# The convolution tile of a fused scan phase: loaded into a staging pair and copied by ACT

**Profile.** The page is one execution under the profiler, slowest core; times in us unless marked ns, Lnnn a source line. Parts: engine busy times, 40 slices in busy tenths (PEclk is TensorE's granted clock), DMA queues, the critical chain, the costliest instruction groups (busy, mean ns, idle before and its releaser), DMA issues. The chain is left out here.

```text
span 9694.8 us, 269037 instructions
## 1 busy us (share of the span) xinstructions
PE 7406.0 (76%) x117190; PEld 3844.0 (40%) x117190; DVE 7587.4 (78%) x6601; ACT 3990.7 (41%) x2886; POOL 1031.1 (11%) x1557
## 2 busy tenths in 40 slices
PE   8868885888888888555577677767779488888887
PEld 4553332333333333111244344434446245555554
DVE  7647776999999999799688788868852577777773
ACT  4410002444444444233345445535532455555553
POOL 0001110000000000000011111111100022222222
PEclk9979997999999999766689889979989799999999
DMA  9769997788788797666699788878979489989998
GB/s 325 243 188 350 350 316 172 222 208 242 219 223 230 210 240 219 167 179 178 155 253 255 201 242 252 251 195 253 257 182 236 86 164 173 170 166 169 170 174 130
DMA packets 1445059, 2087.96 MB, mean 215 GB/s; under 512 B 720966, under 2 KB 1091084, under 8 KB 1366924
## 3 DMA queue, kind: packets, MB, share of 16 engines
q1 hardware_dynamic: 1227404, 1534.59, 61.5%
q0 software_dynamic: 165632, 512.34, 20.6%
q10 hardware_dynamic: 51712, 37.76, 1.3%
HBM read 1390.67 MB, written 693.64 MB: 215 GB/s over the span
## 5 line engine op out<-in xcount | busy, mean ns | idle before, releaser
L700 PE MATMUL ve_ps<-ve_S,held_w_dir 128*128 128x512 f32 x2048 | 1147.9, 644 | 495.1 <-DVE ve_S L686 495.1
L1147 PE MATMUL sd_ps_d<-sd_tile,sd_diag 32*32 32x510 f32 (+1 forms) x27648 | 1077.2, 656 | 512.3 <-DMA sd_tile<-x 491.8
L675 DVE TENSOR_TENSOR_SCAN ve_S<-ve_gate,ve_xn 128x1024 f32<-128x1024 f32 x512 | 1145.5, 2279 | 73.8 <-DMA ve_gate<-gates 45.9
L1032 DVE TENSOR_TENSOR_SCAN sd_S<-sd_gate,sd_xn 128x2048 f32<-128x2048 f32 x256 | 1131.6, 4420 | 56.7 <-PE sd_ps L1105 46.9
L681 DVE TENSOR_TENSOR_SCAN ve_M<-ve_gate,ve_S 128x1024 f32<-128x1024 f32 x512 | 1145.4, 2279 | 2.9 <-DVE ve_S L678 2.8
L1036 DVE TENSOR_TENSOR_SCAN sd_M<-sd_gate,sd_S 128x2048 f32<-128x2048 f32 x256 | 1132.8, 4425 | 8.8
L701 PE MATMUL ve_ps<-ve_M,held_w_neg 128*128 128x512 f32 x2048 | 1114.9, 628 | 0.0
L1605 PE MATMUL ga_ps<-ga_rows,ga_w_att 32*32 32x512 f32 x28672 | 1019.8, 618 | 114.2 <-DMA ga_rows<-maps 88.1
L784 ACT ACTIVATE ve_img<-ve_ps 128x1024 f32<-128x1024 f32 x256 | 492.2, 1923 | 1327.7 <-PE ve_ps L701 1327.7
L1147 PEld LDWEIGHTS sd_ps_d<-sd_tile,sd_diag 32*32 32x32 f32 x27648 | 567.9, 107 | 954.1 <-issue 768.2
L700 PEld LDWEIGHTS ve_ps<-ve_S,held_w_dir 128*128 128x128 f32 x2048 | 393.8, 202 | 1114.4 <-issue 610.7
(11 more groups left out here) (192 smaller groups left out, 10381.4 us busy)
## 6 DMA issues: line engine op xcount, KB each, us to landing
ve_gate<-gates SPq DMA_DIRECT2D x518, 512.0 KB, 5.6
sp_xin<-x SPq DMA_DIRECT2D x128, 1024.0 KB
iv_xin<-x SPq DMA_DIRECT2D x128, 1024.0 KB, 12.7
x<-iv_xin POOLq DMA_DIRECT2D x128, 1024.0 KB, 8.7
ve_img<-x SPq DMA_DIRECT2D x64, 2048.0 KB
pb<-ve_img SPq DMA_DIRECT2D x64, 2048.0 KB
sd_x_in<-x SPq DMA_DIRECT2D x512, 256.0 KB, 5.1
sd_pb_in<-pb SPq DMA_DIRECT2D x512, 256.0 KB, 9.0
```

Of the source, the lines that this page charges most:

```text
L675: dve.tensor_tensor_scan(flat(S[:, d, :], r), flat(gate[d], r), flat(xn, r), 0.0, ALU.mult, ALU.add).then_inc(step, 1)
L700: nc.tensor.matmul(out, w_pos[:, first + d, :], S[:, d, e], start=(d == 0 and extra is None), stop=False)
L1032: dve.tensor_tensor_scan(order(S[:, d, :], d), order(g, d), order(xs, d), 0.0, ALU.mult, ALU.add).then_inc(step, 1)
L1147: last = nc.tensor.matmul(ps_d[C * j:C * j + C, q, :].rearrange("p (r w) -> p r w", w=W)[:, :, c0:c1], diag[C * q:C * q + C, 3 * dy + dx, ...
```

**Starting point.**

| what | value |
|---|---|
| time, median of 3 runs | 9681.6 us (9674.34 to 9689.42) |
| the profiled execution's own time | 9696.44 us |
| its span in the trace | 9694.8 us |
| mean granted clock of TensorE | 0.887 |
| busy over the span: PE, DVE, ACT, POOL | 76%, 78%, 41%, 11% |
| the three phases with taps (first to last tap matmul) | 4746.1 to 7128.3 us |
| DVE busy, 4746 to 5490 us (one such phase) | 643.43 of 744 us |
| PE busy, ACT busy there | 570.72 us, 375.21 us |
| granted clock, DMA share, GB/s there | 0.91, 0.89, 248 |

**Task.**

```python
x = x + L0(_gn(x))      # spectral mixing of the lowest 32 x 32 modes
x = x + L1(_gn(x))      # four directional scans: s = gate * s + x, then relu,
                        # then a 1x1 convolution of the four and relu
x = x + L2(_gn(x))      # depthwise 3x3, zero padding, one kernel per image and
                        # channel, computed from the image's mean by a small MLP
x = x + L3(_gn(x))      # 2x2 gate, 1x1 convolution of 64 channels, 7x7 attention

# L2
pooled = x.mean(axis=(2, 3))
kernels = (relu(pooled @ w1 + b1) @ w2 + b2).reshape(b, NK, 3, 3)
out = lax.conv_general_dilated(xg, wgt, window_strides=(1, 1), padding=[(1, 1), (1, 1)],
                               feature_group_count=b * NK, ...)
```

**Modification.** The tile gets pad columns (264 wide, the image in columns 4 to 259). The rows are loaded into one of two staging buffers, two steps ahead of use, and after the load of `pb` rather than before it. ACT copies a staging buffer into the tile (`place`), when PE is through with the tile's last contents, just ahead of `unload`. DVE writes the mean into the two pad columns once per image, and the mean rows at top and bottom go to the staging buffer. All taps read 256 columns; the small edge matmuls, their tile and the two DVE operations of `kernels_phase` that made it are gone.

```diff
-            tile, out = sb("tile", [P, RD + 2, W]), sb("out", [P, 2, Q, 512])
-            diag, edge = sb("diag", [P, TAPS, C]), sb("edge", [P, 2, 2])
+            tile, out = sb("tile", [P, RD + 2, PITCH]), sb("out", [P, 2, Q, 512])
+            staged = sb("staged", [P, 2, RD + 2, W])
+            diag = sb("diag", [P, TAPS, C])
...
+        d_full = [sem(f"d_full{i}") for i in range(2)]
...
                 def load_rows(n):
                     b, k = dw["b0"] + n // ND, n % ND
-                    if n >= 1:
-                        sp.wait_ge(conved, n)
+                    if n >= 2:
+                        sp.wait_ge(placed, n - 1)
                     for q in range(Q):
...
-                        sp.dma_start(tile[C * q:C * q + C, r0:r1, :], src).then_inc(d_full, 16)
+                        sp.dma_start(staged[C * q:C * q + C, n % 2, r0:r1, :], src).then_inc(d_full[n % 2], 16)
...
                 load_x(1)
+                if dw is not None:
+                    load_rows(1)
                 for n in range(STEPS):
...
-                    if dw is not None and n + 1 < STEPS:
-                        load_rows(n + 1)
                     if n + 1 < STEPS:
                         load_pb(n + 1)
+                    if dw is not None and n + 2 < STEPS:
+                        load_rows(n + 2)
...
+                def place(n):
+                    act.wait_ge(d_full[n % 2], 64 * (n // 2 + 1))
+                    act.wait_ge(prepared, n + 1)
+                    if n >= 1:
+                        act.wait_ge(conved, n)
+                    act.activation(tile[:, :, COL:COL + W], staged[:, n % 2, :, :], ACT.Copy).then_inc(placed, 1)
+
...
                 act.wait_ge(signed, 2)
+                if dw is not None:
+                    place(0)
                 normalise(0)
                 normalise(1)
                 for n in range(STEPS):
...
                     if dw is not None:
+                        if n + 1 < STEPS:
+                            place(n + 1)
                         unload(n)
...
                     if k == 0:
...
-                        dve.tensor_copy(edge[:, :, :], dw["edge"][:, e, 0:3:2].unsqueeze(1).to_broadcast([P, 2, 2]))
-                        dve.tensor_copy(tile[0:C, 0, :], m[0:C, :].to_broadcast([C, W])).then_inc(prepared, 1)
+                        dve.tensor_copy(tile[:, :, COL - 1:COL + W + 1:W + 1], m.unsqueeze(2).to_broadcast([P, RD + 2, 2]))
+                        if n >= 2:
+                            dve.wait_ge(placed, n - 1)
+                        dve.tensor_copy(staged[0:C, n % 2, 0, :], m[0:C, :].to_broadcast([C, W])).then_inc(prepared, 1)
...
                 def taps(n, t0, t1, start):
                     if t0 == 0:
-                        wait_alone(pe, d_full, 64 * n + 64, passed)
-                        wait_alone(pe, prepared, n + 1, passed)
+                        wait_alone(pe, placed, n + 1, passed)
                         if not start:
                             wait_alone(pe, d_counted, n, passed)
-                    for at in range(t0, t1):
-                        dy, dx = ORDER[at]
-                        c0, c1 = (1 if dx == 0 else 0), (W - 1 if dx == 2 else W)
+                    for tap in range(t0, t1):
+                        dy, dx = tap // 3, tap % 3
...
-                    if t0 == 0:
-                        for j in range(Q):
-                            for q in range(Q):
-                                nc.tensor.matmul(ps_d[C * j:C * j + C, q, :].rearrange("p (r w) -> p r w", w=W)[:, :, 0:W:W - 1],
-                                                 eye[C * q:C * q + C, :], edge[C * q:C * q + C, :, :],
-                                                 start=False, stop=False, tile_position=(C * q, C * j))
```

More of the change, by code:

```diff
@@ L846 @@
 EARLY = 2
-ORDER = ((0, 1), (0, 0), (0, 2), (1, 0), (1, 1), (1, 2), (2, 0), (2, 2), (2, 1))
 def scan_depthwise_phase(nc, top, tag, b0, x1, pb, gates, io, norm, x2, mv2, dw):
@@ L879, in scan_depthwise_phase @@
         summed, counted, closing = sem("summed"), sem("counted"), sem("closing")
-        d_full, prepared, conved, evac, d_counted = (sem(n) for n in ("d_full", "prepared", "conved", "evac", "d_counted"))
+        prepared, placed, conved, evac, d_counted = (sem(n) for n in ("prepared", "placed", "conved", "evac", "d_counted"))
+        d_full = [sem(f"d_full{i}") for i in range(2)]
         o_out = [sem(f"o_out{i}") for i in range(2)]
@@ L1055, in prepare @@
                                           dw["kern"][:, e, :].unsqueeze(2).to_broadcast([P, TAPS, C]), ALU.mult)
-                        dve.tensor_copy(edge[:, :, :], dw["edge"][:, e, 0:3:2].unsqueeze(1).to_broadcast([P, 2, 2]))
-                        dve.tensor_copy(tile[0:C, 0, :], m[0:C, :].to_broadcast([C, W])).then_inc(prepared, 1)
-                    else:
-                        dve.tensor_copy(tile[P - C:P, RD + 1, :], m[P - C:P, :].to_broadcast([C, W])).then_inc(prepared, 1)
+                        dve.tensor_copy(tile[:, :, COL - 1:COL + W + 1:W + 1], m.unsqueeze(2).to_broadcast([P, RD + 2, 2]))
+                        if n >= 2:
+                            dve.wait_ge(placed, n - 1)
+                        dve.tensor_copy(staged[0:C, n % 2, 0, :], m[0:C, :].to_broadcast([C, W])).then_inc(prepared, 1)
+                    else:
+                        if n >= 2:
+                            dve.wait_ge(placed, n - 1)
+                        dve.tensor_copy(staged[P - C:P, n % 2, RD + 1, :], m[P - C:P, :].to_broadcast([C, W])).then_inc(prepared, 1)
                 dve.wait_ge(small, 16 * (2 * Q + 1))
@@ L1146, in taps @@
                                 row = 2 * j + dy
[L1147 to L1150, removed]
-                    if t0 == 0:
-                        for j in range(Q):
-                            for q in range(Q):
-                                nc.tensor.matmul(ps_d[C * j:C * j + C, q, :].rearrange("p (r w) -> p r w", w=W)[:, :, 0:W:W - 1],
-                                                 eye[C * q:C * q + C, :], edge[C * q:C * q + C, :, :],
-                                                 start=False, stop=False, tile_position=(C * q, C * j))
+                                last = nc.tensor.matmul(ps_d[C * j:C * j + C, q, :].rearrange("p (r w) -> p r w", w=W), diag[C * q:C * q + C, tap, :],
+                                                        tile[C * q:C * q + C, row:row + 2, COL - 1 + dx:COL - 1 + dx + W],
+                                                        start=(tap == 0), stop=(tap == TAPS - 1), tile_position=(C * q, C * j))
                     if t1 == TAPS:
@@ L1173, in _, with kernels_phase @@
                 turn(STEPS - 1)
-def kernels_phase(nc, top, tag, NB, mv, norm, io, kern, shift, shift_near, edge):
+def kernels_phase(nc, top, tag, NB, mv, norm, io, kern, shift, shift_near):
     with Phase(nc) as mem:
@@ L1207, in _ @@
                 ch.then(dve.tensor_reduce(total[:, :], kern, AX.X, ALU.add))
-                ch.then(dve.tensor_reduce(edge, kern.rearrange("p b (y x) -> p b x y", x=3), AX.X, ALU.add))
-                ch.then(dve.tensor_tensor(edge, edge, norm[:, :, 2].unsqueeze(2).to_broadcast([P, NB, 3]), ALU.mult))
                 ch.then(dve.scalar_tensor_tensor(shift, total[:, :], -1.0, norm[:, :, 2], ALU.mult, ALU.mult))
@@ L1799, in program @@
             shift, shift_near = (dyn.enter_context(nc.sbuf_tensor(n, [P, NB], F32)) for n in ("shift", "shift_near"))
-            edge = dyn.enter_context(nc.sbuf_tensor("edge", [P, NB, 3], F32))
             part = lambda b: slice(b, b + GI)
@@ L1805, in program @@
                     p = part(b - GI)
-                    before = {"b0": b - GI, "kern": kern[:, p, :], "shift": shift[:, p], "shift_near": shift_near[:, p], "edge": edge[:, p, :],
+                    before = {"b0": b - GI, "kern": kern[:, p, :], "shift": shift[:, p], "shift_near": shift_near[:, p],
                               "mean": norm2[:, p, 2], "x3": y, "mv3": mv3[:, p, :]}
@@ L1810, in program @@
                 stats_from_quarters(nc, top, f"st2_{b}_", GI, mv2[:, p, :], t["avg_jc"], t["avg_jc"], norm2[:, p, :])
-                kernels_phase(nc, top, f"kn{b}_", GI, mv2[:, p, :], norm2[:, p, :], io, kern[:, p, :], shift[:, p], shift_near[:, p], edge[:, p, :])
+                kernels_phase(nc, top, f"kn{b}_", GI, mv2[:, p, :], norm2[:, p, :], io, kern[:, p, :], shift[:, p], shift_near[:, p])
             p = part(NB - GI)
```

**After the run.** Run time went up by 0.6%.

The changed kernel took 9740.52 us (median of 4, 9737.2 to 9743.11), the kernel before 9683.06 us (also median of 4): a ratio of 1.006, with a 95% interval of 1.0042 to 1.0077. That is about 57 us more, against 41 us less that was forecast. Between the two profiled executions, from which all rows come, the difference is 43 us.

The account below looks back on a forecast made before the run. DVE was taken to set the pace in the three tap phases. A gain of 31 us from the add's wait (211 against 242) and some 10 us from fewer late `forward` matmuls gave 9642 us, range 9585 to 9715.

Parts of the forecast that it names:

- DVE sets the pace: Three phases with taps: DVE busy nearly all the time, its one large idle before the add, 241.7 us over 95 steps.
- the loads two steps ahead take the DMA out of the chain: Tile loads in the tap phases: rows get a whole step more to land; 491.8 us of PE idle had waited for DMA.
- the early taps start 6.7 us after the scan: Each tap step, from next scan's start T: copy ends at T+2.5, unload at T+6.7, which the early taps need.
- the add comes 4.6 us after the early taps: Each tap step: 5.3 us from first early tap to add, less about 0.7 of edge matmuls, puts the add at T+11.3.
- The 5.3 us: Kernel before, one step's timeline: time from first early tap to the add, edge matmuls about 0.7 us of it.
- 211: DVE's idle before the add: 2.2 us in each of 96 steps, 211 us against 242, a gain of 31 us.
- 10 us would come from fewer late matmuls of: Tap phases: fewer late `forward` matmuls would save some 10 us, besides the 31 us from the add's wait.
- The forecast called the starts even: Phase starts: little change, as `normalise` waits for the tile but PE's taps did so before.
- The way to the other side that was named: Early taps slow every step after 4 us PE idle: add waits 3.0 us, 46 us more, 9728 us; slower given 0.23.

**Why the prediction was wrong.**

The main cause of the outcome is the place of the copy. In the changed kernel ACT copies the tile only when DVE has ended its second pair of scans, and the unload, and with it the counting that frees the PSUM tile, stands behind the copy. Nearly every step therefore has the chain scan end, copy (2.34 us), unload and count (4.1 us), early taps and `turn` (5.97 us), add, and DVE waits about 3 us for its end. With the two lines on ACT swapped, so that the unload comes first, and nothing else altered, the kernel took 9460.2 us in place of 9740.5, and DVE's idle before the add fell from 279 to 24 us.

The forecast had this chain, and priced one link of it too low. Its steps one by one:

- *That DVE sets the pace, and that the add's wait is the loss to work on* was right. The wait was 242 us before and 279 us after, and the kernel with the unload first, which has almost none of it left, is 2.4% faster than before.
- *That the loads two steps ahead take the DMA out of the chain and that ACT comes in its place* was right: the 10 us wait after each gate load is gone, and 360 of the 482 us for which PE waits ahead of the taps are ended by ACT's counting.
- *That the early taps start 6.7 us after the scan* was right: 6.45 us, with the copy at 2.34 us where 2.5 was put down, and the unload at 4.13 where 4.2 was.
- *That the add comes 4.6 us after the early taps, 5.3 us less 0.7 for the edge matmuls* is the step that failed. In a step that stands for most it was 5.97 us, 1.4 us more. The 5.3 us came from a single step in which `turn` ran at full clock; in the changed kernel PE was granted 0.50 for the taps and 0.57 for `turn`. And the 0.7 us are no saving there: with the edge matmuls put back, on zeros, the kernel took 9737.2 us against 9734.6, and the add came 6.00 us after the taps. So the add waited 279 us in all in place of 211, which is 68 us of the 98 us between forecast and result.
- *That 10 us would come from fewer late matmuls of* `forward` failed in the sum. DVE did wait less for PE before the first scan of a pair, 23.0 us in place of 46.7; but at the start of each phase `normalise` stands behind the copy, and DVE's wait for it rose from 5.0 to 38.3 us in all three. The forecast called the starts even; they became 10 us longer. Together that is some 20 us more of the 98. The 10 us that are left are not accounted for; the medians lie 57 us apart, the two profiled executions 43.
- *The way to the other side that was named*, early taps at the slow clock in every step, a wait of 3.0 us and 9728 us, comes close in its numbers (2.94 us on average and 9740.5) and was given too small a chance. Its reason is only half of what happened, and part of the match is luck: the early taps ran at the slow clock in the step of the 5.3 us too. What was new is that `turn` did as well, and that the edge matmuls then saved nothing.

The trace of the kernel before had steps from which the link could have been priced. In this one PE had stood idle for 4.72 us, near the 4 us that the forecast itself put down for every step:

```profile
4800.20 4.07 PE L1147 MATMUL sd_ps_d<-sd_tile,sd_diag 32*32 32x512 f32 x64 [4.72 <-DMA sd_tile<-x]
...
4804.38 2.02 PE L1131 MATMUL sd_ps<-sd_y,sd_eye 32*32 32x512 f32 x32
...
4806.57 2.29 DVE L1043 TENSOR_TENSOR sd_x_in<-sd_x_in,sd_ps 128x2048 f32<-128x2048 f32 x1 [3.68 <-PE sd_ps L1131]
```

The rows are the early taps, `turn` and the add. `turn` was slow, and the add came 6.37 us after the taps. Less the 0.7 us, an estimate from this step is 5.7 us and an add's wait of 3.3 us a step, more than the 2.5 us of before.

**What to carry to other kernels.**

Where an engine gets a new operation, list what it waits for and what stands behind it in that engine's queue: an operation that waits for a late signal belongs behind the work that is ready before it. Here that order was worth 280 us, five times the effect of the whole change. When a stretch of PE's work follows an idle of some microseconds, price it from several steps with a like history and take their spread as the range, as one step can be a lucky one. Where that stretch runs at the slow clock, count nothing for small work taken out of it until a run shows it.

**What the runs showed of the hardware.**

The clock turned two savings into something other than their size. With 2 of the tile's 10 rows copied, 1.71 us less of copy ahead of the early taps brought 219 us in 95 steps, 2.3 us a step, more than its own time, as in about half of the steps the add then had no wait left. Leaving out the 0.8 us of edge matmuls between the taps and `turn` brought nothing (9734.6 us against 9737.2), since `turn` then ran 2.46 us in place of 1.63.

The length of PE's idle just before does not tell by itself at which clock the work behind it runs. In the kernel with the shorter copy two steps in a row had 2.27 us of PE idle ahead of the taps; in one the add came 4.88 us after them, with 0.39 us of wait, in the other the granted clock was 1.00 throughout and `turn` was done before DVE was ready. In the kernel before, `turn` took 2.02 us in a step after 4.72 us of idle and 1.21 us in one after 11.44 us. What decides where the slow stretch falls was not tested.
